# Last key tile of an attention kernel: lower and upper part of the probabilities in one array pass with v's upper part

## What was changed

For the last key tile alone, rows 0 to 59 of one operand hold the lower part of the probabilities and rows 64 to 123 the upper part, which ScalarE writes there in a second copy. v's upper part lies twice in `v_hi` (rows 0 and 64), and v's lower part stands in rows 64 to 123 of `v_lo` over zeros. One pass with `v_hi` then gives two of the three products, one with `v_lo` the third: four matmuls of 124 rows stand for six of 60. The wait for `lower_done` moves ahead of all of them. The ScalarE copy waits for the matmuls of three steps before, as the ring of `p_lo` has three places.

```diff
@@ -52,6 +52,8 @@
 FIRST_COLS = S // P * P
 SCALE = DK ** -0.5
 SPREAD_AT = 96
+
+TWICE_AT = 64
 
 
 def tile_rows(t):
@@ -172,11 +174,21 @@
                                         pattern=[[-1, SPAD]], channel_multiplier=TILE).then_inc(constant_step, 1)
                 pool.wait_ge(constant_step, 5)
                 for t in range(TILES):
-                    nc.gpsimd.memset(v_hi[:, t, :, DK:DK + 1].bitcast(F32), 1.0)
-                    nc.gpsimd.memset(v_lo[:, t, :, DK:DK + 1].bitcast(F32), 0.0)
+                    if t < TILES - 1:
+                        nc.gpsimd.memset(v_hi[0:TILE, t, :, DK:DK + 1].bitcast(F32), 1.0)
+                    else:
+
+                        nc.gpsimd.memset(v_hi[0:TWICE_AT, t].bitcast(F32), 0.0).then_inc(constant_step, 1)
+                        pool.wait_ge(constant_step, 6)
+                        nc.gpsimd.memset(v_hi[0:LAST, t, :, DK:DK + 1].bitcast(F32), 1.0)
+                    if t < TILES - 1:
+                        nc.gpsimd.memset(v_lo[0:TILE, t, :, DK:DK + 1].bitcast(F32), 0.0)
+                    else:
+                        nc.gpsimd.memset(v_lo[0:TWICE_AT + LAST, t].bitcast(F32), 0.0)
                 nc.gpsimd.memset(k_padded[0:DK, 1].bitcast(F32), 0.0)
                 nc.gpsimd.memset(q_hi[:, S:SPAD].bitcast(F32), 0.0).then_inc(constant_step, 1)
-                pool.wait_ge(constant_step, 6)
+                pool.wait_ge(constant_step, 7)
+                nc.gpsimd.memset(v_hi[TWICE_AT:TWICE_AT + LAST, TILES - 1, :, DK:DK + 1].bitcast(F32), 1.0)
                 nc.gpsimd.memset(k_padded[DK:P, 0].bitcast(F32), 0.0)
                 nc.gpsimd.memset(k_hi1[DK:DK + TILES, :, :].bitcast(F32), 1.0)
 
@@ -216,7 +228,7 @@
         w_qk = sb("w_qk", [P, 2, 2, KC, P], F32R)
         probs = sb("probs", [TILE, FULL_RING, S])
         p_hi = sb("p_hi", [TILE, HI_RING, S], F32R)
-        p_lo = sb("p_lo", [TILE, LO_RING, S], F32R)
+        p_lo = sb("p_lo", [P, LO_RING, S], F32R)
         qk_f = sb("qk_f", [P, 2, S])
         qk_lo = sb("qk_lo", [P, 2, S], F32R)
         k_hilo = sb("k_hilo", [P, 2, S], F32R)
@@ -258,6 +270,7 @@
         biased = sem("biased")
         exped = sem("exped")
         upper_done = sem("upper_done")
+        twice_done = sem("twice_done")
         lower_done = sem("lower_done")
         pv_done = sem("pv_done")
         ctx_copied = sem("ctx_copied")
@@ -507,8 +520,14 @@
                 def lower_v(b, t):
                     m = tile_rows(t)
                     pool.wait_ge(v_hi_done, b * TILES + (t + 1))
-                    nc.gpsimd.tensor_tensor(v_lo[0:m, t, :, 0:DK], v_f[0:m, t % 2].rearrange("p (h n) -> p h n", n=DK),
+                    r = 0 if t < TILES - 1 else TWICE_AT
+                    if r:
+
+                        pool.wait_ge(v_lo_done, b * TILES + t)
+                    nc.gpsimd.tensor_tensor(v_lo[r:r + m, t, :, 0:DK], v_f[0:m, t % 2].rearrange("p (h n) -> p h n", n=DK),
                                             v_hi[0:m, t, :, 0:DK].bitcast(F32), ALU.subtract).then_inc(v_lo_done, 1)
+                    if r:
+                        pool.wait_ge(v_lo_done, b * TILES + (t + 1))
 
                 for part in range(3):
                     lower_pair(0, 0, part)
@@ -578,6 +597,9 @@
                     nc.scalar.activation(a, a, ACT.Exp).then_inc(exped, 1)
                     act.wait_ge(pv_done, b * STEPS + (s - HI_RING + 1 + BASE))
                     act.wait_ge(exped, b * STEPS + (s + 1))
+                    if t == TILES - 1:
+                        act.wait_ge(pv_done, b * STEPS + (s - LO_RING + 1 + BASE))
+                        nc.scalar.activation(p_lo[TWICE_AT:TWICE_AT + m, s % LO_RING], a, ACT.Copy).then_inc(twice_done, 1)
                     nc.scalar.activation(p_hi[0:m, s % HI_RING], a, ACT.Copy).then_inc(upper_done, 1)
 
                 def upper_v(b, t):
@@ -585,6 +607,9 @@
                     act.wait_ge(v_taken, b * TILES + (t + 1))
                     if t == 0 and b is not FIRST_IMAGE:
                         act.wait_ge(pv_done, b * STEPS + BASE)
+                    if t == TILES - 1:
+                        nc.scalar.activation(v_hi[TWICE_AT:TWICE_AT + m, t, :, 0:DK],
+                                             v_f[0:m, t % 2].rearrange("p (h n) -> p h n", n=DK), ACT.Copy)
                     nc.scalar.activation(v_hi[0:m, t, :, 0:DK], v_f[0:m, t % 2].rearrange("p (h n) -> p h n", n=DK),
                                          ACT.Copy).then_inc(v_hi_done, 1)
 
@@ -814,6 +839,16 @@
                         pe.wait_ge(v_lo_done, b * TILES + TILES)
                     if t == 0:
                         pe.wait_ge(ctx_copied, b * NH + (h + BASE))
+                    if t == TILES - 1:
+                        pe.wait_ge(twice_done, b * NH + (h + 1))
+                        pe.wait_ge(lower_done, b * STEPS + (i + 1 + BASE))
+                        for v in (v_lo, v_hi):
+                            for n in range(2):
+                                mm = nc.tensor.matmul(ct[0:DK + 1, n, 0:HALF], v[0:TWICE_AT + m, t, h],
+                                                      p_lo[0:TWICE_AT + m, i % LO_RING, n * HALF:(n + 1) * HALF],
+                                                      start=False, stop=(v is v_hi))
+                        mm.then_inc(pv_done, 1)
+                        return
                     pe.wait_ge(upper_done, b * STEPS + (i + 1))
                     for v in (v_hi, v_lo):
                         for n in range(2):
@@ -1469,8 +1504,8 @@
 
     kept = dict(through)
     kept.update({
-        "v_hi": sb("v_hi", [TILE, TILES, NH, DK + 1], F32R),
-        "v_lo": sb("v_lo", [TILE, TILES, NH, DK + 1], F32R),
+        "v_hi": sb("v_hi", [P, TILES, NH, DK + 1], F32R),
+        "v_lo": sb("v_lo", [P, TILES, NH, DK + 1], F32R),
         "k_hi1": sb("k_hi1", [DK + TILES, 2, S], F32R),
         "ctx_sb": sb("ctx_sb", [SPREAD_AT + TILES, SPAD]),
         "q_hi": sb("q_hi", [P, SPAD], F32R),
```

## The program it belongs to

```python
q, k, v = heads(x @ w_q + b_q), heads(x @ w_k + b_k), heads(x @ w_v + b_v)
bias = (dist_bias[dist_idx] + dir_bias[dir_idx]).transpose(2, 0, 1)
scores = einsum('bhid,bhjd->bhij', q, k) / sqrt(DK)
attn = softmax(scores + bias[None], axis=-1)
ctx = einsum('bhij,bhjd->bhid', attn, v)          # S = 900 tokens
attn_out = layer_norm(ctx @ w_o + b_o + x, ln1_g, ln1_b)
ff = gelu(attn_out @ w1 + b1) @ w2 + b2
out = layer_norm(ff + attn_out, ln2_g, ln2_b)
```

## Where the time went without the edit

| | |
|---|---|
| measured, median of 3 | 3511.85 us |
| the profiled execution, its own time | 3513.61 us |
| its span in the profile | 3511.9 us |
| TensorE matmul busy | 3334.4 us (95%) |
| VectorE / ScalarE / GpSimd busy | 1957.9 / 1696.8 / 1927.5 us |
| matmuls in the program's run | 15890 |
| six matmuls of `weigh_values`, first and last start | 113.0 to 1998.7 us |

### One profiled run, no edit

The page is one execution under the profiler, slowest core; times in us unless marked ns, Lnnn a source line. Parts: engine busy times, 40 slices in busy tenths (PEclk is TensorE's granted clock), DMA queues, the critical chain, the costliest instruction groups (busy, mean ns, idle before and its releaser), DMA issues. The chain is left out here.

```text
span 3511.9 us, 48695 instructions
## 1 busy us (share of the span) xinstructions
PE 3334.4 (95%) x15890; PEld 2678.3 (76%) x15890; DVE 1957.9 (56%) x3031; ACT 1696.8 (48%) x2206; POOL 1927.5 (55%) x1135
## 2 busy tenths in 40 slices
PE   4999999999999999999999789999999999999998
PEld 3767767767777677677677478888888888888886
DVE  2665675675666756756757754444344444434443
ACT  2575675675665756756756633333222333322232
POOL 2676785776775867857767633334333343343331
PEclk9999999999999999999999899999999999999999
DMA  6653453543543534535436331111111111111110
GB/s 183 120 139 90 104 128 80 122 108 89 146 111 76 134 92 99 132 74 123 114 91 146 84 105 37 46 40 40 46 44 36 36 40 42 43 40 49 36 30 16
DMA packets 126949, 290.58 MB, mean 83 GB/s; under 512 B 33758, under 2 KB 57566, under 8 KB 126166
## 3 DMA queue, kind: packets, MB, share of 16 engines
q1 hardware_dynamic: 120378, 268.28, 30.5%
q10 hardware_dynamic: 6384, 19.96, 2.1%
HBM read 165.43 MB, written 36.08 MB: 57 GB/s over the span
## 5 line engine op out<-in xcount | busy, mean ns | idle before, releaser
L504 POOL TENSOR_TENSOR p_lo<-probs,p_hi 120x900 fp32r<-120x900 f32 (+1 forms) x512 | 1090.5, 2144 | 455.4 <-ACT p_hi L581 420.9
L666 DVE CUSTOM_DVE_ANT_0 st<-st,bias 120x900 f32<-120x900 f32 x512 | 561.7, 1105 | 256.1 <-PE st L779 252.6
L681 DVE TENSOR_TENSOR probs<-st,bias 120x900 f32<-120x900 f32 (+1 forms) x512 | 556.1, 1091 | 258.9 <-PE st L806 213.4
L1229 ACT ACTIVATE g<-h_ps,b_col 128x384 f32<-128x384 f32 (+1 forms) x304 | 175.7, 578 | 970.8 <-PE h_ps L1419 970.8
L1312 DVE TENSOR_TENSOR h_lo<-g,h_hi 128x384 fp32r<-128x384 f32 (+1 forms) x304 | 212.8, 700 | 753.9 <-ACT h_hi L1234 749.6
L578 ACT ACTIVATE probs<-probs 120x900 f32<-120x900 f32 (+1 forms) x512 | 485.9, 949 | 232.3 <-DVE probs L681 227.4
L581 ACT ACTIVATE p_hi<-probs 120x900 fp32r<-120x900 f32 (+1 forms) x512 | 490.4, 958 | 49.3 <-ACT probs L578 3.0
L1052 POOL TENSOR_TENSOR res<-res,g_row 128x512 f32<-128x512 f32 (+1 forms) x111 | 152.6, 1402 | 472.6 <-PE z_ps L1407 458.9
L1433 PE MATMUL y_ps<-w_hi,h_hi 128*128 128x512 f32 (+1 forms) x912 | 366.7, 402 | 3.6 <-DVE h_lo L1312 2.4
L1433 PE MATMUL y_ps<-w_hi,h_lo 128*128 128x512 f32 (+1 forms) x912 | 359.7, 394 | 0.0
L1433 PE MATMUL y_ps<-w_lo,h_hi 128*128 128x512 f32 (+1 forms) x912 | 359.0, 394 | 0.0
(11 more groups left out here) (117 smaller groups left out, 5858.7 us busy)
## 6 DMA issues: line engine op xcount, KB each, us to landing
bias<-skew SPq DMA_DIRECT2D x256, 210.9 KB, 4.7
w_qk<-qk_weights SPq DMA_DIRECT2D x64, 512.0 KB, 5.8
q_hi<-q_hi SPq DMA_DIRECT2D x128, 225.0 KB, 3.9
x_lo<-x_t SPq DMA_DIRECT2D x32, 450.0 KB, 5.5
k_hilo<-k_padded SPq DMA_DIRECT2D x64, 225.0 KB, 2.8
k_hi<-k_padded SPq DMA_DIRECT2D x64, 225.0 KB, 4.5
k_hilo<-qk_lo SPq DMA_DIRECT2D x64, 225.0 KB, 4.0
q_lom<-qk_lo SPq DMA_DIRECT2D x64, 225.0 KB, 4.1
```

Source lines behind the costliest of these rows:

```text
L504: nc.gpsimd.tensor_tensor(p_lo[0:m, s % LO_RING], probs[0:m, s % FULL_RING], p_hi[0:m, s % HI_RING].bitcast(F32), ALU.subtract).then_inc(l ...
L666: nc.vector.tensor_tensor_reduce(a, a, window(h, TILE, top), 1.0, -3e38, ALU.add, ALU.max, maxima[:, t:t + 1]).then_inc(maxed, 1)
L681: nc.vector.tensor_tensor(halves(probs[0:m, s % FULL_RING, :]), ring[HELD["S", s]][0:m, :, 0:HALF], window(h, m, top), ALU.add).then_inc(b ...
```

## Forecast, written ahead of the run

TensorE was taken to set the pace for most of an image. Of 27 us at most, 5 x 8 x 0.42 = 17 us was counted and nothing for three heads: 3495 us, range 3485 to 3509.

## Measured

The edit hardly moved the run time (-0.46%).

With the change the kernel takes 3495.12 us (median of 6 runs, 3491.95 to 3501.94) against 3513.57 us before, measured beside it (median of 6). The ratio is 0.9954, 95% interval 0.9944 to 0.9964: 18.5 us less by the medians. The profiled execution's span is 3493.7 us, against 3511.9; TensorE has 15762 matmuls, 128 fewer, and is busy 3298.5 us (94%), 35.9 us less.

What follows compares the result with a forecast made beforehand.

Steps and rivals of the forecast that it cites:

- pricing them by the spacing of the pairs: Last tile on TensorE: pairs start 0.42 us apart, so two matmuls fewer save 0.42 us; 64 tiles, 27 us at most.
- Five heads of eight: TensorE's saved slot counted in full for five heads of eight in each image, 17 us, and nothing for three.
- the saved slot turned into waiting: Heads without a projection: TensorE busy only 17.40 of 20.00 us, GpSimd 19.62, so the saved slot becomes waiting.
- one stretch of 20 us: 718 to 738 us, heads without a projection: TensorE busy 17.40 of 20.00 us, GpSimd 19.62; so TensorE does not hold every head.
- the four matmuls that stay keep their slot: Last tile on TensorE: the four remaining matmuls keep their slot, since 60-row matmuls take as long as those of 120 rows.
- The added ScalarE pass does hide where it was said to: One 0.96 us ScalarE pass per last tile has room in heads with a projection, where ScalarE was idle 5.51 us.
- The 61 us feared on the slow side: Later lower part delays GpSimd's chain in every head, 64 x 0.96 = 61 us, ending about 3546 us; slower given 0.07.

## Review

### Why the prediction was right, and what in it was wrong

The total was right: 3495 us was forecast, 3495.12 us measured, 18.5 us less than before. The parts behind it were not all right; they offset each other, so that the total fell within a microsecond is luck. Heads are counted from 0 here, and the time of a head is the stretch from ScalarE's copy of the context before it to its own.

**The main cause of the gain.** TensorE does two matmuls fewer in each last tile, and this is worth one pair slot of about 0.42 us (pairs of matmuls in a row start that far apart), but only in the heads in which TensorE sets the pace. With just those two matmuls left out of the kernel before, heads 1, 2, 3 and 6 of an image became 0.40 to 0.44 us shorter and heads 4 and 5 stayed as they were; that kernel took 3500.35 us against 3513.65, and 3492.48 us in the one of its five runs that lost least to the granted clock. So the step of pricing them by the spacing of the pairs, not by the length of a record, held: by the mean record of 0.37 us, two matmuls would have been 0.74 us.

**Five heads of eight was right for an image at the full clock, though on thin evidence.** The forecast counted five heads of eight in full and nothing for three. In an image at the full clock the traces also show five: 1, 2, 3, 6 and, over the change of image, 0. Head 7 gains only in images in which TensorE's granted clock dropped in head 6; in the others it keeps its 27.6 us, as TensorE then waits about 0.7 us for VectorE in it. In heads 4 and 5 the slot is worth nothing, with or without the added copy: head 4 took 22.25 us before, 22.23 us after and 22.25 us with the two matmuls left out and no copy. There the saved slot turned into waiting, as the forecast said. In all eight images ScalarE starts the copy of these two heads straight from its own work, with no idle time ahead of it. The end of head 4 in the third image, before:

```profile
724.00 0.56 PE L824 MATMUL ct<-p_lo,v_hi 60*65 60x450 f32 x2
...
724.88 0.94 ACT L568 ACTIVATE x_hi<-x_lo 128x900 fp32r<-128x900 f32 x1
...
725.72 0.90 ACT L595 ACTIVATE ctx_sb<-ct 65x900 f32<-65x900 f32 x1
```

The copy starts 1.16 us after the modelled end of the head's last matmul; in head 5 it is 0.34 us. With the two matmuls left out it is 1.57 and 0.74 us, one slot more, at the same length of the stretch. Followed back in head 4, ScalarE had worked without a pause since 721.07 us, when it had waited 1.08 us for VectorE, which had waited 1.62 us for TensorE, which had waited 1.15 us for GpSimd's lower part. So GpSimd sets the pace at the end of head 4, and in head 5 it was busy 19.98 of 22.10 us. The forecast had this from one stretch of 20 us across the end of head 4 and over half of head 5, and took it for the state of three heads; which other heads gain could not be read from that stretch.

**That the four matmuls that stay keep their slot, since 60 rows take as long as 120, was wrong.** Each record of a 60-row matmul is about as long as that of a 120-row one (363 to 395 ns against 367 to 369 ns), but the change from tall matmuls to 60-row ones and back costs time between records: weight loads of the kernel before stood idle 0.32 and 0.36 us there. When all six matmuls were kept and only made 120 rows tall, heads 1, 2, 3 and 6 became 0.14 to 0.18 us shorter and the kernel took 3502.41 us against 3512.93. So the 124 rows are part of the gain, beside the smaller number: 0.42 + 0.15 = 0.57 us, and heads 1, 2 and 3 lost 0.53 to 0.57 us with the change. The Trainium skill, in TensorE: Matmul & The Clock Gate, section LDWEIGHTS, says that a weight load's time goes by its columns and not by its rows; the loads agree (134 ns for 60x65, 137 ns for 120x65). The same page, section Step-by-step: what each phase is for, says that TensorE pulls weight loads ahead of running matmuls where the row groups do not conflict or the load goes to a background buffer. In this trace the loads within the tall matmuls are ahead, the first 60-row load is not; why not, no run here shows.

**The added ScalarE pass does hide where it was said to, and costs where no price was put on it.** Put into the kernel before by itself it cost 3.3 us in all, and by the traces nothing in six heads and 0.3 us each in heads 5 and 6. For head 5 it was followed through: ScalarE made the new copy first and `p_hi` 0.96 us later, GpSimd, which had been working without a pause, stood idle 0.30 us, VectorE's wait for a free buffer went from 1.62 to 1.92 us, and the head grew by 0.30 us. With the two copies in the other order head 5 went back to its old length and head 6 gained another 0.37 us; that kernel took 3492.05 us. In head 6 the link was not followed row by row. The 61 us feared on the slow side, a delay of 0.96 us in every head, was far off: in six heads GpSimd and ScalarE had the time to spare.

**The sum.** In the two profiled executions the last copy of a context starts 18.3 us earlier. The first starts 0.7 us earlier; over the images heads 1, 2 and 3 give 14.8 us and head 0 gives 5.1 us; heads 4 and 5 together cost 2.4 us, through the added copy; and heads 6 and 7 together give only 0.1 us. Those two lost what they gained, mostly to the clock: in two images head 6's stretch had a granted clock of 0.87 and was 2.5 us longer than before, and the last image, with no next image's projections beside it, lost 2.2 us in them. Over all stretches but the last, the estimate of the time lost to a lower granted clock (stretch length x (1 - granted clock)) was 17.8 us after and 14.4 us before. The forecast had 5 x 8 x 0.42 = 17 us: the right slot and about the right number of heads, with no term for the taller matmuls (5 x 8 x 0.15 = 6 us), none for the copy (-(0.32 + 0.29) x 8 = -5 us) and none for the clock.

### What to carry to other kernels

Price a matmul by the distance from its start to the next start, and look at the weight loads on both sides for gaps marked "issue": in a row of tall matmuls, a few of 60 rows cost more here than their own records show, so filling unused rows can pay even without a saved matmul. Then ask of each stage separately which engine sets its pace; a slot saved in a stage that GpSimd paces is worth nothing, and a helper copy put ahead of that engine's input costs there what it hides elsewhere, so put it behind.

### What the runs showed of the hardware that was not expected

TensorE's granted clock drops for a few microseconds in some images and not in others, at the same few places, and this moves single runs by several microseconds. One such place in the kernel before, TensorE's timeline in head 6:

```profile
767.96 0.67 PE L754 MATMUL st<-x_hi,w_qk 128*128 128x450 f32 x2 [2.10 <-DVE probs L681]
768.47 0.58 PE L754 MATMUL st<-x_lo,w_qk 128*128 128x450 f32 x2
768.89 1.53 PE L754 MATMUL st<-x_hi,w_qk 128*128 128x450 f32 x4
770.21 0.95 PE L754 MATMUL st<-x_lo,w_qk 128*128 128x450 f32 x2
770.96 0.95 PE L754 MATMUL st<-x_hi,w_qk 128*128 128x450 f32 x2
```

After an idle time of 2.10 us, behind VectorE, pairs that had started 0.42 us apart start 0.75 us apart, and the stretch has a mean granted clock of 0.93, so for a part of it the clock was at the lower of its two levels, 1.2 in place of 2.4 GHz (from 769.5 to 771.0 us the granted clock is 0.50). Such stretches were 1.5 to 1.7 us longer than the same head at the full clock (28.47 against 26.96 us for head 2, 64.89 against 63.19 us for head 0). Behind a drop in head 6 part came back in the next stretch: heads 6 and 7 together took 53.1 to 53.3 us with it and 52.0 us without, and with the upper copy first 51.9 us against 51.3 to 51.4. There were 8 stretches with a drop in the trace before, the last stretch left aside, 8 in that of the change, and 14 in that of the kernel with two matmuls left out, which is why that kernel gained 13.3 us where its heads promised about 20. The idle time alone does not decide it: in the first and the sixth image of the trace before TensorE waits the same 2.10 us at this place, and the clock stays at 1.00 (24.37 and 24.33 us for head 6, where the five images with a drop take 25.84 to 25.90). What does decide it was not tried.
